# A depthwise FIR pass on TensorE: halves of the channels over 16 sequences in place of halves of the sequences over 256 channels

## The diff under test

The pass goes by halves of the channels: each half takes 128 channels of all 16 sequences, so a product has 16 x 9 = 144 columns and there are 256 of them in place of 512. Three products share a bank (3 x 144 = 432 elements, as 6 x 72 before), and each tap matrix is loaded once. `V` keeps its size, but a row of it holds 128 channels, so that a run of a `VD` load or an `FT` store is 512 bytes in place of 1024; the number of store and load DMAs doubles. The loads of the second half wait for the stores of their own group of four sequences, not for all. The `V` loads of the first 7 sequences are issued before the wait for the end of the last delta rule, and the taps after the `V` loads. The third stage's first loads wait for two of the four groups of the last stores.

```diff
-BATCH = 8
+CW = C // 2
+EARLY_V = 7
-PER_BANK = 6
+PER_BANK = 3
-        V = view(take(BATCH * NWIN * C), BATCH * NWIN * C, "p (w c) -> p w c", c=C)
+        V = view(take(B * NWIN * CW), B * NWIN * CW, "p (w c) -> p w c", c=CW)
...
+            def load_v(half, s):
+                cw = slice(CW * half, CW * half + CW)
+                sp.dma_start(V[:, NWIN * s:NWIN * s + NWIN:2, :],
+                             VD[s, :, cw].rearrange("(a p) c -> p a c", p=P)).then_inc(v_in.sem, 16)
+                sp.dma_start(V[:, NWIN * s + 1:NWIN * s + NWIN:2, :],
+                             VD[s, WIN:VROWS - WIN, cw].rearrange("(a p) c -> p a c", p=P)).then_inc(v_in.sem, 16)
+
+            def store_lw(half, s):
+                cw = slice(CW * half, CW * half + CW)
+                for f in range(2):
+                    src = V[WIN * f:WIN * f + WIN, NWIN * s:NWIN * s + NWIN, :]
+                    dst = FT[s, :, 1 + f, cw]
+                    sp.dma_start(dst[0:LI].rearrange("(n p) c -> p n c", p=WIN),
+                                 src[:, 0:NWIN - 1, :]).then_inc(lw_out[s // 4].sem, 16)
+                    sp.dma_start(dst[LI:L], src[0:LT, NWIN - 1, :]).then_inc(lw_out[s // 4].sem, 16)
...
+                if i + 1 == nseq:
+                    sp.wait_ge(v_out.sem, nseq * 64)
+                    sp.wait_ge(pad_out.sem, 16 * 2 * (nseq // 4))
+                    sp.wait_ge(*conv_done(i, 6))
+                    for early in range(EARLY_V):
+                        load_v(0, early)
                 sp.wait_ge(*o_done(i, T))
                 both(FT[i, :, 3, :], dtok, d_out.sem)
...
+            for s in range(EARLY_V, nseq):
+                load_v(0, s)
+            sp.wait_ge(tz_out.sem, nseq * 8 * 16)
+            sp.wait_ge(*d_out(nseq, 0))
+            for n in range(ntaps + RING):
+                load_taps(n)
+            sp.wait_ge(*evictions(0, ngroup - 1))
+            sp.wait_ge(*evictions(0, ngroup - 2))
+            for s in range(nseq):
+                store_lw(0, s)
+            for s in range(nseq):
+                sp.wait_ge(*lw_out[s // 4](1, 0))
+                load_v(1, s)
+            for n in range(ntaps + RING, 2 * ntaps):
+                load_taps(n)
+            sp.wait_ge(*evictions(1, ngroup - 1))
+            sp.wait_ge(*evictions(1, ngroup - 2))
+            for s in range(nseq):
+                store_lw(1, s)
+            for q in range(2):
+                sp.wait_ge(*lw_out[q](2, 0))
...
                     for c in range(c0, c1):
-                        last = mm(PS[:, n % 8, BATCH * NWIN * (c - c0):BATCH * NWIN * (c - c0 + 1)],
-                                  TZ[:, (half * (C // GROUP) + c // GROUP) % RING, c % GROUP, :], V[:, :, c],
+                        last = mm(PS[:, n % 8, nseq * NWIN * (c - c0):nseq * NWIN * (c - c0 + 1)],
+                                  TZ[:, (half * (CW // GROUP) + c // GROUP) % RING, c % GROUP, :], V[:, :, c],
                                   start=True, stop=True)
```

More of the change, by code:

```diff
@@ L514, in build @@
         fir_dve = signal("fir_dve", 0)
-        lw_out = signal("lw_out", 0)
+        lw_out = [signal("lw_out%d" % q, 16 * 4 * 4) for q in range(4)]
         f_in = signal("f_in", 32)
@@ L611, in build @@
         groups = []
-        for g0 in range(0, C, GROUP):
+        for g0 in range(0, CW, GROUP):
             for c0 in range(g0, g0 + GROUP, PER_BANK):
@@ L676, in _ @@
                     store_h(i + 1)
+                if i + 1 == nseq:
[4 more added lines that the diff above has]
+                        load_v(0, early)
                 sp.wait_ge(*o_done(i, T))
                 both(FT[i, :, 3, :], dtok, d_out.sem)
-            sp.wait_ge(tz_out.sem, nseq * 8 * 16)
-            sp.wait_ge(v_out.sem, nseq * 64)
@@ L683, in _, with load_taps @@
-            sp.wait_ge(*s_out(nseq, 0))
-            sp.wait_ge(*d_out(nseq, 0))
+            ntaps = CW // GROUP
+            def load_taps(n):
+                if n >= RING:
+                    done = n - RING
+                    last = max(g for g in range(ngroup) if groups[g][0] < GROUP * (done % ntaps + 1))
+                    sp.wait_ge(fir_ps.sem, done // ntaps * ngroup + last + 1)
+                sp.dma_start(TZ[:, n % RING].rearrange("p c m -> p (c m)"),
+                             TZD[:, GROUP * n:GROUP * n + GROUP].rearrange("p c f m -> p (c f m)")).then_inc(tz_in[n % RING].sem, 16)
@@ L685, in _ @@
             sp.wait_ge(h_out.sem, nseq * 16)
             sp.wait_ge(hn_out.sem, nseq * 16)
[L687 to L723, removed]
@@ L724, in _ @@
-            sp.wait_ge(lw_out.sem, 16 * 4 * nseq)
+            sp.wait_ge(*s_out(nseq, 0))
+            for s in range(EARLY_V, nseq):
[8 more added lines that the diff above has]
+                store_lw(0, s)
@@ L742, in _ @@
             load_hb(0)
+            for q in range(2, 4):
+                sp.wait_ge(*lw_out[q](2, 0))
             def refill(j):
@@ L969, in _ @@
             body(nseq - 1, LAST_PE)
-            for half in range(nseq // BATCH):
-                pe.wait_ge(v_in.sem, 16 * 2 * BATCH * (half + 1))
+            for half in range(2):
+                pe.wait_ge(v_in.sem, 16 * 2 * nseq * (half + 1))
                 for g, (c0, c1) in enumerate(groups):
@@ L976, in _ @@
                     if c0 % GROUP == 0:
-                        n_in = half * (C // GROUP) + c0 // GROUP
+                        n_in = half * (CW // GROUP) + c0 // GROUP
                         pe.wait_ge(*tz_in[n_in % RING](n_in // RING, 16))
@@ L990, in _ @@
             for g in range(ngroup - 8, ngroup):
-                pe.wait_ge(*evictions(nseq // BATCH - 1, g))
+                pe.wait_ge(*evictions(1, g))
             def squares(i, n):
@@ L1521, in window @@
                 act.wait_ge(fir_ps.sem, n + 1)
-                A(V[:, :, c0:c1], PS[:, n % 8, 0:BATCH * NWIN * (c1 - c0)].rearrange("p (c w) -> p w c", c=c1 - c0),
+                A(V[:, :, c0:c1], PS[:, n % 8, 0:nseq * NWIN * (c1 - c0)].rearrange("p (c w) -> p w c", c=c1 - c0),
                   ACT.Copy).then_inc(fir_act.sem, 1)
-            for half in range(nseq // BATCH):
+            for half in range(2):
                 for g in range(ngroup):
@@ L1895, in window @@
                 dve.wait_ge(fir_ps.sem, n + 1)
-                CP(V[:, :, c0:c1], PS[:, n % 8, 0:BATCH * NWIN * (c1 - c0)].rearrange("p (c w) -> p w c", c=c1 - c0)
+                CP(V[:, :, c0:c1], PS[:, n % 8, 0:nseq * NWIN * (c1 - c0)].rearrange("p (c w) -> p w c", c=c1 - c0)
                    ).then_inc(fir_dve.sem, 1)
-            for half in range(nseq // BATCH):
+            for half in range(2):
                 for g in range(ngroup):
@@ L2171, in rest @@
                 result_half(1)
-            dve.wait_ge(lw_out.sem, 16 * 4 * nseq)
+            for q in range(4):
+                dve.wait_ge(*lw_out[q](2, 0))
             dve.memset(arena[:, art:art + cleared], 0.0).then_inc(setup_dve.sem, 1)
```

## The computation

```python
def fir(x, filt):                       # depthwise, causal: one filter per channel
    y = _dwconv_causal(x.reshape(b, Ll, H * DV), filt.reshape(H * DV, -1))
    return y.reshape(b, Ll, H, DV)
short, long_, wide = (fir(v, fir_s), fir(v, fir_l), fir(v, fir_wd))
gate_in = jnp.concatenate([hidden_states, _stats(short), _stats(long_), _stats(wide),
                           _stats(delta_out), _stats(v)], -1)
...
o = w_ctx[..., 0:1] * short + w_ctx[..., 1:2] * long_ + w_ctx[..., 2:3] * wide \
    + w_ctx[..., 3:4] * delta_out + w_val * v
```

## Where the time went without the edit

| what | value |
|---|---|
| median of 3 runs | 6623.35 us (6622.35 to 6627.09) |
| profiled execution, and its span | 6621.4 us, 6619.6 us |
| PE busy, share of the span | 5660.3 us (86%) |
| share of the chain that ended last: PE, DVE, DMA | 76%, 10%, 1% |
| FIR matmul records (L986), busy, idle before them | 1024, 219.0 us, 119.4 us |
| its evictions: L1896 128x432, L1522 128x432 | 608 ns, 541 ns mean |
| tap loads (`arena<-TZD`), median to landing | 32 of 1024 KB, 4.8 us |

### Its profile

How to read it: one execution, slowest core, us unless ns; L and a number is a source line. 1 busy time by engine, 2 the same in 40 slices (tenths; PEclk the granted TensorE clock), 3 DMA queues, 4 the chain that set the end, 5 groups by cost and what they waited for, 6 DMA issues and landing times.

```text
span 6619.6 us, 107825 instructions
## 1 busy us (share of the span) xinstructions
PE 5660.3 (86%) x38488; PEld 4434.8 (67%) x38488; DVE 3499.5 (53%) x6361; ACT 2423.2 (37%) x6323; POOL 1324.9 (20%) x1031
## 2 busy tenths in 40 slices
PE   3999999999999875378988888988898898898898
PEld 2777777777777765356666666666766666676676
DVE  4445544455444410265656556566566665656654
ACT  2455545555455510032332333233233233323323
POOL 0000000000000000141443244144144233414413
PEclk7999989999899955589988988988899898888898
DMA  2111111111110146300000000000000000000000
GB/s 105 60 40 57 41 44 60 40 57 41 44 60 28 38 163 194 99 18 28 25 8 25 28 8 21 28 13 16 28 25 8 25 25 11 21 28 8 22 28 4
DMA packets 190621, 268.31 MB, mean 41 GB/s; under 512 B 76560, under 2 KB 158736, under 8 KB 185392
## 3 DMA queue, kind: packets, MB, share of 16 engines
q1 hardware_dynamic: 190128, 261.14, 12.2%
HBM read 178.93 MB, written 98.96 MB: 42 GB/s over the span
## 4 chain that ended last, share of the span: by engine, by line
PE 76%; DVE 10%; issue 5%; ACT 5%; SPq 2%; DMA 1%; POOL 1%; DVEq 0%; ACTq 0%; POOLq 0%
PE PS L1264 8%; PE PS L1150 5%; PE PS L1327 4%; PE PS L909 4%; PE PS L1119 4%; PE PS L894 3%; PE PS L1184 3%; PE PS L986 3%; PE PS L817 3%; PE PS L1195 3%; PE PS L942 2%; PE PS L837 2%; PE PS L1034 2%; PE PS L935 2%; PE PS L1233 2%
## 5 line engine op out<-in xcount | busy, mean ns | idle before, releaser
L1603 ACT ACTIVATE arena<-PS,arena 128x256 f32<-128x256 f32 (+4 forms) x1088 | 573.6, 545 | 540.0 <-DVE arena L2050 532.0
L2286 POOL TENSOR_SCALAR arena<-arena 128x100 f32<-128x100 f32 x17 | 8.2, 485 | 2774.5 <-DVE arena L2201 2771.9
L1150 PE MATMUL PS<-arena 64*128 64x256 f32 (+3 forms) x2048 | 439.6, 549 | 113.3 <-ACT arena L1603 67.3
L1861 DVE TENSOR_TENSOR arena<-arena,PS 128x512 f32<-128x512 f32 (+1 forms) x320 | 193.5, 605 | 542.2 <-PE PS L909 541.0
L1184 PEld LDWEIGHTS PS<-cst,arena 128*128 128x128 f32 (+1 forms) x2880 | 334.9, 148 | 204.3 <-issue 112.1
L1184 PE MATMUL PS<-cst,arena 128*128 128x128 f32 (+1 forms) x2880 | 411.6, 295 | 60.6 <-ACT arena L1603 30.3
L2050 DVE TENSOR_REDUCE arena<-PS 128x2 f32<-128x1024 f32 (+4 forms) x416 | 443.1, 1065 | 14.3
L1667 ACT ACTIVATE arena<-PS 128x272 f32<-128x272 f32 x288 | 114.5, 397 | 734.7 <-PE PS L1264 734.7
L2056 DVE COPY arena<-PS 128x512 f32<-128x512 f32 (+1 forms) x544 | 349.6, 681 | 27.3 <-PE PS L1184 25.5
L1327 PE MATMUL PS<-arena,w_wd 128*128 128x272 f32 x1152 | 333.9, 416 | 0.5 <-DVE arena L2147 0.5
L2043 DVE TENSOR_TENSOR PS<-PS,cst 128x256 f32<-128x256 f32 (+2 forms) x352 | 193.5, 550 | 261.1 <-PE PS L1150 260.2
(11 more groups left out here) (269 smaller groups left out, 12124.7 us busy)
## 6 DMA issues: line engine op xcount, KB each, us to landing
arena<-FT SPq DMA_DIRECT2D x17, 2560.0 KB, 9.2
FT<-arena SPq DMA_DIRECT2D x80, 512.0 KB, 3.7
arena<-x SPq DMA_DIRECT2D x16, 2048.0 KB, 7.6
arena<-TZD SPq DMA_DIRECT2D x32, 1024.0 KB, 4.8
TZD<-WRD SPq DMA_DIRECT2D x128, 128.0 KB, 4.7
arena<-VD SPq DMA_DIRECT2D x16, 640.0 KB, 9.3
arena<-hnD SPq DMA_DIRECT2D x17, 544.0 KB, 3.6
hD<-arena SPq DMA_DIRECT2D x16, 544.0 KB, 3.8
```

The source lines that it names most:

```text
L1150: last = mm(PS[:, 2 * (n % 2) + e, w * r:w * r + w], qT[rows, m, tok(t)], kz[rows, 0:w], start=True, stop=True)
L1603: last = A(dst, src, ACT.Exp, bias=nmax[:, t % 2, at:at + 1], accum_out=rsum[:, t % 2, at:at + 1])
```

## Forecast, written ahead of the run

The FIR pass was taken to lie wholly on the path, its products bound by weight loads at half clock. Products -155, first wait -15, middle and last stores +14 sum to -156 us: about 6468 us, range 6430 to 6530.

## On the chip

Run time went down by 1.5%.

The changed kernel takes 6522.8 us (6519.01 to 6526.3) where the one before takes 6622.85 us in the same runs: a ratio of 0.9848, 95% interval 0.9831 to 0.9866, about 100 us less.

The account below looks back on a forecast made before the run.

Parts of the forecast that it names:

- A 72-column product pays for loading 128 weight columns, and the data set the time once there are 144.: FIR products: weight load sets 0.428 us for 72 columns; 144 columns take about 0.25 us at full clock, 0.49 at half.
- The clock rises, since the array then streams without the pauses that the weight loads leave, as the delta rule did at 1.00.: FIR products: granted clock goes from 0.50 to full, as weight loads no longer leave pauses.
- At full clock a product takes 0.25 us, so the products save 155 us.: FIR products: 256 of 144 columns take 64 us in place of 219 for 512, saving 155 us.
- The rival of a clock that stays at 0.50: FIR products: at half clock they save just 94 us, kernel about 6530 us; no chance of its own given.
- The first wait falls from 43 to about 28 us: Wait before the first half's products: some 6 MB to load for 13.5 MB, saving 15 us.
- The middle grows by a fifth, less a shorter wait for the stores, from 75 to 86 us: Transfers between the halves: 512-byte runs make 75 us 90, less 4 for a wait not covering all stores.
- The end costs 3 us net: Last stores of the FIR pass: +8 us for shorter runs, less 5 for the third stage's earlier first load.

## Review

### Why the kernel got faster by 100 us and not by 156

The forecast was 6468 us, 156 us less than before; the kernel took 6522.8 us. **The main cause of the gain is the wider product**: 256 products of 144 columns in place of 512 of 72 took 126.7 us for 219.0, which is 92.3 of the 96.6 us between the two spans. With each wide product split again into two of 72, and all else as changed, the products took 219.0 us and the kernel 6621.4 us, as before the change. **What kept the gain from 156 us is the strided read of the wide product's moving operand, the windows in `V`, with 512 bytes from one column to the next**: 247 ns a matmul record, where the same columns side by side took 123.

The steps of the prediction stand in italics.

*A 72-column product pays for loading 128 weight columns, and the data set the time once there are 144.* The first part is in keeping with the runs. At a granted clock of 0.50 a record of 72 columns takes 214 ns, before the change and again with the split. With the columns side by side a record of 144 takes 240 ns at that clock, 1.67 ns a column, and 214 ns are 128 such columns: as many as the weights have. That it is the load of the weights is inferred from this; no run used fewer weight columns. In the second part it is the data that set the time, but at a price that hangs on how the columns lie, as the third step shows.

*The clock rises, since the array then streams without the pauses that the weight loads leave, as the delta rule did at 1.00.* It rose, from 0.50 in all products before to 1.00 a few microseconds into each half. The reason is not shown: the 72-column products followed one another without a gap as well (109.50 of 110.00 us busy at 0.50), and the delta rule held 1.00 with gaps (34.61 of 40.00 us busy). In the changed kernel the rise gave nothing back, since a record took 247 ns at either clock.

*At full clock a product takes 0.25 us, so the products save 155 us.* **This step failed; it is the mis-sized term.** The product took 0.495 us at full clock, and the saving was 92 us. The price came from 128-column products of the delta rule, whose moving operand lies side by side; the operand of the FIR products has 512 bytes from one column to the next. With the columns side by side a record took 123 ns in place of 247, and the kernel 6462.6 us. It was the same with neighbouring elements of the tap tile as the operand while the evictions stayed strided (6465.6 us), so the read is the cause and not the evictions; 528 bytes in place of 512 did not help (258 ns). The strided read takes 247/144 = 1.72 ns a column of a record, and the clock does not change that: a bank was filled every 1.48 us both while the clock was low and after it had risen. In products of 72 columns this price cannot be seen: at 1.72 ns a column they would take 124 ns, and a record took 214. That holds for the split products, also 512 bytes apart; what the 1024 bytes of the kernel before cost was not measured.

The Trainium skill states in "Advanced Engine Details and Errata", section "SBUF Cachelines", that accesses which hit a new 16-byte line each time pay a penalty. The trace is in keeping with that: columns 512 bytes apart took twice the time of neighbouring ones at full clock. That the line is the reason no run here shows, as no jump shorter than 512 bytes was tried.

*The rival of a clock that stays at 0.50* was priced at 94 us of savings in the products, and 92 were measured. That is a coincidence: 144 columns at 1.2 GHz make 240 ns, the strided read 247. The granted clock and the run with the columns side by side tell the two apart. The upper end of the predicted range, 6530 us, is the time forecast for that rival, so it is by the same luck that 6522.8 us lies within the range.

*The first wait falls from 43 to about 28 us*: 25.7. *The middle grows by a fifth, less a shorter wait for the stores, from 75 to 86 us*: it went from 76.0 to 88.2; no row of the kernel before stood behind the fifth. *The end costs 3 us net*: 7.3. Twice as many small stores at 0.64 us of issue each go with 51.8 us of issues in place of 41.7, and the first load of the third stage follows the last issue at once in place of 3.5 us later. The three together come to +1.9 us where -1 was forecast: the transfers cancel out, as the run with the split products shows on its own. That the issues set the pace of the last stores is read from their unbroken row and from a DMA share that fell from 0.86 to 0.74, and was not tried.

### What to carry to other kernels

Before you price a wider matmul from another one in the profile, compare how their moving operands lie in memory: a cost that hides behind the weight load today sets the time once that load is halved. To tell a slow clock from a slow operand, look at the spacing of the evictions across a change of the clock: if it stays, the clock is not what bounds. A regrouping that halves the runs of its DMAs can give back elsewhere what it saves: here 17.6 us less in the first wait, 19.5 us more in the middle gap and the end.

### What the runs showed of the hardware

A 32-bit moving operand with 512 bytes between its columns enters at 1.72 ns a column of a matmul record at either granted clock; side by side it takes 0.85 ns (123 ns for 144 columns) at 1.00, and 1.67 ns (240 ns) at 0.50. At half clock the jump costs 3% (1.48 us for 1.44 us a bank), at full clock it doubles the time.

Loads from DRAM in runs of 512 bytes ran at 290 GB/s where runs of 1024 ran at 350. The Trainium skill ("DMA: Bandwidth & Descriptors", section "Why small descriptors are slow (HBM only)") gives a fixed overhead of about 3 cycles a packet beside one for each 32 bytes; an estimate from that page, with this overhead alone, is 35 cycles for 1024 bytes and 2 x 19 for twice 512, a loss of 8%. The trace shows the direction, with 17%.
